# A ring of 12 weight slots, 12 weight units scaled after the routing tables, an even token load, a convolution split and the last tiles reordered

### Which function is being tuned?

```
wnorm = sqrt(sum over the 9-step window of x*x)
h = relu(tanh(conv(x) * where(wnorm < 1, 1, 1/(wnorm+eps))) + bias)
h = h + attention(layernorm(h))            # state = 0.9*state + 0.1*k v^T
# mixture of experts on xt = layernorm(h)
topw, sel = top_k(xt @ gate_w.T, 2);  topw = softmax(topw)
def kan_linear(x, base_w, spline_w, scaler):
    return silu(x) @ base_w.T + einsum('nic,oic->no', b_splines(x), spline_w * scaler[..., None])
for i in range(8):
    ey = kan_linear(kan_linear(xt, w1[i]) * kan_linear(xt, w2[i]), w3[i])
    out += gate(i) * ey
```

### What was edited?

- The ring has 12 slots in place of 8, and loads run 10 units ahead. Four units are scaled in each iteration, until 36 are done. Units 36 to 43 are scaled after the routing tables, ahead of the first tile's features, and 44 to 47 after the first tile step; their stores are issued there too, as are the loads of units 46 and 47.
- The token layout `xt` is padded from 125 to 128 rows.
- The input of group 1 is loaded ahead of the raw weights. The convolutions of the first two sequences of group 0 run ahead of the window-sum matmuls.
- At the end, `hidden` of the last tile comes ahead of `last_layer` of tile NT-4; ScalarE's list is reordered with it, and on VectorE `silu_mid` of the last tile moves behind `left_mid` of the one before.

```diff
-WPS = 5
-NWG = 48
-SLOTS = 8
-AHEAD = 6
+WPS = 4
+NWG = 36
+SLOTS = 12
+AHEAD = 10
...
-        xt = sb("xt", [L, B * C])
+        xt = sb("xt", [D, B * C])
...
             for part, (lo, hi) in enumerate(PARTS):
+                pe_conv(pe, 0, part)
                 pe.wait_ge(s["xsq_ready"], part + 1)
...
             sp.dma_start(wg[:], wgate).then_inc(n_ld, 16)
+            sp_group(sp, 1)
             held(sp)
...
             load_rows(2, 0)
+            for n in range(NWG, 44):
+                sp_unit(sp, n)
...
                     first_blocks(t)
+                if t == 1:
+                    for n in range(44, NWB):
+                        sp_unit(sp, n)
...
# TensorE
-            for t in range(NT - 2, NT):
-                last_layer(t - 3, (t - 3) % 2)
-                hidden(t, t % 2)
-            for t in range(NT - 3, NT):
+            last_layer(NT - 5, 1)
+            hidden(NT - 2, 0)
+            hidden(NT - 1, 1)
+            for t in range(NT - 4, NT):
                 last_layer(t, t % 2)
...
# ScalarE
             tile_step(NT - 2, 0)
-            tile_step(NT - 1, 1)
+            half_of_h2(NT - 2, 0)
+            squares_mid(NT - 3)
+            start_mid(NT - 2, 0)
             half_of_h2(NT - 1, 1)
             squares_mid(NT - 2)
+            gated(NT - 4, 0)
             start_mid(NT - 1, 1)
...
# VectorE, in each iteration
-                for i in range(4):
-                    dve_weight(dve, it, i)
+                dve_weight(dve, it, 0)
+                dve_weight(dve, it, 1)
...
                 dve_hot(dve, it - 2)
+                if it > 0:
+                    dve_weight(dve, it, 2)
                 dve_stats1(dve, it)
...
-                dve_weight(dve, it, 4)
+                if it == 0:
+                    dve_weight(dve, it, 2)
+                dve_weight(dve, it, 3)
...
+            for n in range(NWG, 44):
+                dve_unit(dve, n)
             cubes_in(0, 0)
             bases_in(0)
             left_in(0, 0)
             right_in(0, 0)
-            for t in range(4):
+            tile_step(0, 0)
+            for n in range(44, NWB):
+                dve_unit(dve, n)
+            for t in range(1, 4):
                 tile_step(t, t % 2)
...
             product(NT - 1, 1)
             cubes_mid(NT - 2)
-            silu_mid(NT - 1, 1)
             bases_mid(NT - 2)
             left_mid(NT - 2, 0)
+            silu_mid(NT - 1, 1)
             cut_mid(NT - 1)
             right_mid(NT - 2, 0)
```

More of the change, by code:

```diff
@@ L342, in unit, with dve_unit @@
             return w3, wst[n % SLOTS][:, BLK:RAW].unsqueeze(1).broadcast_to([D, NB, D])
[L344 to L348, removed]
+        def dve_unit(dve, n):
             dve.wait_ge(w_loaded[n % SLOTS], 16 * (n // SLOTS + 1))
@@ L352, in dve_weight @@
             nc.vector.tensor_tensor(to, w3, scaler, ALU.mult).then_inc(s["w_scaled_by_dve"], 1)
+        def dve_weight(dve, it, i):
+            if it * WPS + i < NWG:
+                dve_unit(dve, it * WPS + i)
         PARTS = ((0, EARLY), (EARLY, B))
@@ L361, in pe_setup @@
             for part, (lo, hi) in enumerate(PARTS):
+                pe_conv(pe, 0, part)
                 pe.wait_ge(s["xsq_ready"], part + 1)
-                pe.matmul(wsq_ps[part][:, lo:hi], const("band", L), xsq[:, lo:hi], start=True, stop=True
+                pe.matmul(wsq_ps[part][:, lo:hi], const("band", L), xsq[0:L, lo:hi], start=True, stop=True
                           ).then_inc(s["window_sums"], 1)
@@ L496, in act_squares @@
             for lo, hi in PARTS:
-                nc.scalar.activation(xt[:, lo * C:hi * C], xt[:, lo * C:hi * C], ACT.Square
+                nc.scalar.activation(xt[0:L, lo * C:hi * C], xt[0:L, lo * C:hi * C], ACT.Square
                                      ).then_inc(s["x_squared"], 1)
@@ L652, in dve_window_sums @@
                 dve.wait_ge(s["x_squared"], part + 1)
-                nc.vector.tensor_reduce(xsq[:, lo:hi], xt[:, lo * C:hi * C].rearrange("p (b c) -> p b c", c=C),
+                nc.vector.tensor_reduce(xsq[:, lo:hi], xt[0:L, lo * C:hi * C].rearrange("p (b c) -> p b c", c=C),
                                         AX.X, ALU.add).then_inc(s["xsq_ready"], 1)
@@ L942, in _ @@
             for it in range(NSTEP):
-                sp_group(sp, it + 1)
+                if it > 0:
+                    sp_group(sp, it + 1)
                 sp_h2(sp, it - 2)
@@ L1021, in _ @@
             for it in range(NSTEP):
-                pe_conv(pe, it, 0)
-                pe_conv(pe, it, 1)
+                if it > 0:
+                    pe_conv(pe, it, 0)
+                    pe_conv(pe, it, 1)
                 pe_conv(pe, it, 2)
@@ L1487 @@
     from concourse.bass_utils import run_bass_kernel_spmd
-    xtok = np.asarray(x).transpose(1, 0, 2).reshape(L, B * C)
+    xtok = np.zeros((D, B * C), np.asarray(x).dtype)
+    xtok[:L] = np.asarray(x).transpose(1, 0, 2).reshape(L, B * C)
     xt = np.asarray(x).transpose(2, 0, 1).reshape(C, B * L)
```

### Where does the old version spend its time?

One profiled execution on the slowest core, in us unless ns is written; L12 is line 12 of the kernel. 1 busy time (PEld: TensorE's weight loads), 2 busy tenths in 40 slices (PEclk: granted clock), 3 DMA queues, 4 the chain that ended last, 5 costly groups with the idle time before them and its releaser, 6 DMA issues.

```text
span 1018.8 us, 26634 instructions
## 1 busy us (share of the span) xinstructions
PE 934.3 (92%) x7954; PEld 910.3 (89%) x7954; DVE 857.1 (84%) x1821; ACT 627.4 (62%) x1467; POOL 265.3 (26%) x221
## 2 busy tenths in 40 slices
PE   1899883399999999999999999999999999999994
PEld 1677763399999999999999999999999999999994
DVE  2898887479888888888888888888888888888864
ACT  1343441486776667777777766677777777666741
POOL 2247777201121211222122112111112111122122
PEclk9997976599999999999999999999999999999997
DMA  6999999231000000100006686210000000000100
GB/s 194 347 386 383 371 374 338 64 96 38 11 11 10 10 11 10 13 13 10 10 10 196 188 253 193 57 12 10 13 11 10 10 10 10 10 10 10 11 6 8
DMA packets 57208, 95.33 MB, mean 94 GB/s; under 512 B 9245, under 2 KB 38909, under 8 KB 57053
## 3 DMA queue, kind: packets, MB, share of 16 engines
q1 hardware_dynamic: 42426, 86.54, 24.6%
q0 software_dynamic: 14752, 8.44, 6.2%
HBM read 267.38 MB, written 32.82 MB: 295 GB/s over the span
## 4 chain that ended last, share of the span: by engine, by line
PE 81%; DVE 7%; DMA 6%; POOL 3%; issue 2%; ACT 1%; SPq 0%; DVEq 0%; POOLq 0%
PE bank L1050 51%; PE bank L1062 26%; POOL routed L645 2%; DMA w_scaled<-wst 2%; DMA wst<-wraw 2%; DVE wst L352 1%; PE bank L380 1%; DMA wg<-wgate 1%; DMA routed<-rows,pos 1%; PE bank L1039 1%; DMA out<-ye,tag 0%; DVE st L715 0%; POOL rstd L617 0%; DVE feat_mid L1425 0%; PE bank L487 0%
## 5 line engine op out<-in xcount | busy, mean ns | idle before, releaser
L1050 PE MATMUL bank<-feat_in,wb 128*128 128x128 f32 x4752 | 543.2, 276 | 4.0 <-DVE feat_in L1385 4.0
L1050 PEld LDWEIGHTS bank<-feat_in,wb 128*128 128x128 f32 x4752 | 537.7, 193 | 4.3 <-DVE feat_in L1385 4.3
L1062 PE MATMUL bank<-wb,feat_mid 128*128 128x128 f32 x2376 | 278.8, 277 | 6.6 <-DVE feat_mid L1431 6.6
L1062 PEld LDWEIGHTS bank<-wb,feat_mid 128*128 128x128 f32 x2376 | 273.1, 194 | 7.0 <-DVE feat_mid L1431 7.0
L1232 POOL DMA_INDIRECT out<-ye,tag x66 | 124.6, 1888 | 479.9 <-ACT ye L1171 442.8
L1144 ACT ACTIVATE g<-bank 128x256 f32<-128x256 f32 x66 | 25.3, 383 | 232.7 <-PE bank L1050 232.7
L1425 DVE SCALAR_TENSOR_TENSOR feat_mid<-u_mid,p_mid 128x256 f32<-128x256 f32 x264 | 94.5, 421 | 2.3
L1112 ACT ACTIVATE dist_mid<-u_mid 128x256 f32<-128x256 f32 x264 | 87.5, 405 | 1.4 <-DVE u_mid L1393 1.4
L1240 POOL DMA_DIRECT2D tag<-routed x66 | 36.9, 559 | 187.9 <-DMA out<-ye,tag 176.8
L645 POOL DMA_INDIRECT routed<-rows,pos x64 | 79.4, 1241 | 23.4 <-issue 18.7
L1411 DVE TENSOR_TENSOR a_mid<-a_mid,m_mid 128x1024 f32<-128x1024 f32 x66 | 80.7, 1223 | 1.0 <-ACT a_mid L1162 1.0
(11 more groups left out here) (133 smaller groups left out, 944.0 us busy)
## 6 DMA issues: line engine op xcount, KB each, us to landing
wb<-w_scaled SPq DMA_DIRECT2D x390, 512.0 KB
wst<-wraw SPq DMA_DIRECT2D x48, 576.0 KB, 7.7
wb<-wbase SPq DMA_DIRECT2D x396, 64.0 KB
w_scaled<-wst SPq DMA_DIRECT2D x42, 512.0 KB, 9.6
xr<-routed SPq DMA_DIRECT2D x66, 64.0 KB, 1.9
xs<-x SPq DMA_DIRECT2D x8, 250.0 KB, 7.4
out<-h SPq DMA_DIRECT2D x8, 234.0 KB
tag<-routed POOLq DMA_DIRECT2D x66, 1.0 KB, 2.0
```

Source lines behind the costliest of these rows:

```text
L1050: mm = pe.matmul(hid_ps[p][k // 2][:, k % 2, :], wb[k][:, c, :], feat_in[p][:, c, :], start=(c == 0), stop=(c == KC - 1))
L1062: mm = pe.matmul(y_ps[p], feat_mid[p][:, c, f, :], wb[4 + f][:, c, :], start=(f == 0 and c == 0), stop=(f == 1 and c == KC - 1))
```

### How long did it take before?

| what | value |
|---|---|
| median of 3 runs | 1027.43 us (1021.97 to 1029.14) |
| the profiled execution | 1020.84 us, span 1018.8 us |
| granted TensorE clock, mean | 0.961 |
| busy: TensorE, VectorE, ScalarE, GpSimd | 92%, 84%, 62%, 26% |
| loads `wst<-wraw` | 48 of 576.0 KB |
| stores `w_scaled<-wst` | 42 of 512.0 KB |
| chain that ended last: L1050, L1062 (the experts' matmuls) | 51%, 26% |

### Faster or slower?

Change in run time: +0.52%.

The change made the kernel slower: 1028.95 us, median of 20 runs (1024.31 to 1033.79), beside 1022.56 us before (20 runs). The ratio is 1.0052, with a 95% interval of 1.0036 to 1.0068: by the ratio some 5 us, by the medians 6.4, clear of the noise but under 1%.

What follows compares the result with a forecast made beforehand. The first stage was taken as held by transfers and nearly as hard by VectorE. From 1027.4 us, 18 us less there (12 + 3 + 3.4) and 3.5 us more at the end gave about 1013 us, between 1004 and 1022.

Steps and rivals of the forecast that it cites:

- Eight units land in VectorE's idle 10.25 us ahead of the first tile and cost nothing.: Ahead of the first tile: eight late scalings, 9.8 us, fit in VectorE's idle 10.25 us and cost nothing.
- 12 us less from the 12 stores, 2 loads and 12 scalings together.: First stage: about 19 us of transfer and 14.6 us of VectorE scalings leave; GpSimd's loop limits the gain to 12 us.
- The start gives 3 + 3.4 = 6.4 us.: At the start: even token load shortens the parameter wait by 3 us, half the convolutions move into idle time, 3.4 us.
- The other four units fit in VectorE's next wait.: After the first eight late units: the remaining four of the twelve scalings fit in VectorE's next wait.
- The new tail costs 3.5 us.: Last tiles: the new order brings the features of NT-2 near 1003 in place of 999.45, 3.5 us more.
- The case that the prediction gave for the other side: GpSimd's loop sets the period, start gives 3 us, late units delay first tiles 4 us, end loses 7: 1035 us.

Runs made afterwards that it cites:

- the new start alone: Kernel before plus only the 128-row token layout, group 1's input loaded early and the first two convolutions ahead of the norms: 1013.66 us, ratio 0.9905.
- five executions: Profiles of the change, the change again and three edits of it, sharing one first-stage instruction list: last positions from 159.70 to 165.60 us.

### Why was the prediction wrong?

The prediction was 1013 us, from 1004 to 1022, with 70% on faster by over 1%; the change measured 1028.95 us against 1022.56, a ratio of 1.0052. The sum started from 1027.4 us, the median of three runs, which is 4.9 us over that of twenty; so the start value hid a part of the miss: 14.5 us less were forecast, and 6.4 us more came.

**The main cause of the outcome** is that the eight weight scalings put behind the routing tables run back to back on VectorE while GpSimd still issues the last group's scatters (the indirect transfers that put each token's row in its expert's place), and hold it up. One scatter took 9.98 us where its neighbours took 0.97, from 0.03 us after the first scaling began to 0.86 us after the last ended (168.50 to 178.48 us), with 0 GB/s of transfers in the last 6.5 us of it, and the first tile's rows came 9 us later for it. With the scalings alone moved behind the scatters, and nothing else, the kernel took 1019.73 us in place of 1028.36. The second cause is the reordered tail: with the old order of the last tiles alone put back it took 1023.47 us. The third is a slower start of the tiles, 3.5 us in the profile, where the late stores stand in the queue beside the tiles' loads. What the change gains, it gains at the start: the kernel before with the new start alone took 1013.66 us. One step after the other: the start gives -9.0 us, the units' part (ring, late scalings and their stores) put on top of it +9.8 (1013.66 to 1023.47 us, on different chips), and the tail on top of both +4.9. The price of the units' part hangs on that order: put alone into the kernel before, it cost 16.8 us, as the second group's input then stood behind ten weight loads and a convolution waited 6.21 us for it.

Point by point:

- *Eight units land in VectorE's idle 10.25 us ahead of the first tile and cost nothing.* This is the step that failed, with 9.0 us. The idle time was read as VectorE's alone; that it began beside the last two of eight scatters on the critical path, and that scatters lengthen beside scalings, was left out of the sum. The trace of before gave a warning, though not of the size: there one scaling, a small operation and four more scalings stretched three scatters to 1.72, 1.98 and 1.96 us in place of 0.98. VectorE's and GpSimd's timelines of the kernel before:

```profile
96.55 1.22 DVE L352 TENSOR_TENSOR wst<-wst 128x1024 f32<-128x1024 f32 x1
97.69 0.16 DVE L752 SCALAR_TENSOR_TENSOR shift<-mv,rstd 117x4 f32<-117x4 f32 x1
97.76 4.63 DVE L352 TENSOR_TENSOR wst<-wst 128x1024 f32<-128x1024 f32 x4
...
96.96 1.72 POOL L645 DMA_INDIRECT routed<-rows,pos  x1 [0.87 <-DVE pos L922]
98.99 1.98 POOL L645 DMA_INDIRECT routed<-rows,pos  x1 [0.30 <-issue]
101.27 1.96 POOL L645 DMA_INDIRECT routed<-rows,pos  x1 [0.30 <-issue]
```

- *12 us less from the 12 stores, 2 loads and 12 scalings together.* It was mis-sized. From the new start alone to the whole change the last positions came 165.42 - 159.70 = 5.7 us earlier in the best of five executions, and 3.1 us on the mean of the five (162.36). The step took the transfers and VectorE for the limit. But GpSimd's root of the norm came every 16.73 us before on the mean (59.75 to 143.41 in five steps) and every 15.57 after (52.91 to 130.78): its loop of eight scatters and two roots, with VectorE's positions between, closed in at once. The gain in it is the size of one held scatter. With the new start alone three scatters of a group were stretched by a scaling, and the shortest steps from group to group took 16.4 us; in the change two are, and they take 15.4. No run took the scalings away from beside these scatters, so this stays a reading of the traces. The transfer engines' busy share doesn't tell it: it was 0.98 to 0.99 after, at a tenth fewer bytes per microsecond.
- *The start gives 3 + 3.4 = 6.4 us.* The mechanism was right and the size a little low. With the even token load, put at 3 us by a guess, the parameters landed 7.7 us earlier (9.86 beside 17.59); the half of the convolutions that is left there takes 3.76 us where the whole took 6.86. With the start alone that was worth 7.5 us at the last positions and 9.0 us in the median.
- *The other four units fit in VectorE's next wait.* They do on VectorE, but their stores and the eight before them don't: 12 stores and 2 loads (7.5 MB) now stand in the queue while the tiles start, the first of them issued at 185.64 us because the list has them behind the first rows' loads. TensorE waited 1.21 us for a weight block's semaphore and 2.81 us for a row load, and this stretch took 3.5 us more than before. The prediction had delayed first tiles only as a case on the other side. With that row load put ahead of the last four stores, the stretch shrank by 1.3 us and the kernel took 1028.87 us beside 1028.36, no less.
- *The new tail costs 3.5 us.* This held: 4.2 us in the profile and 4.9 us by putting it back. `silu_mid`, VectorE's first write to the features of the second-last tile, waits for the last layer of tile NT-4 (NT is the number of tiles), which now comes 8 us later, and behind it in VectorE's list stand the features of NT-3, which TensorE needs at once.

The case that the prediction gave for the other side named GpSimd's loop, the late units and the tail, and had three of the four effects; it missed the held scatter, the largest, and its 1035 us came near the 1028.95 in part by luck, as it also counted 3 us for a start that gave 9.0 and 7 us for a tail that cost 4.9. The range of 1004 to 1022 us was too narrow for a change of four parts, of which one was costed at nothing without a row for it.

What the runs leave open: scalings behind the scatters and the old tail were not run together. Taken off the 1028.36 us of the change on the same chip, their two gains (8.6 and 4.9) would leave about 1015 us, an estimate; the new start alone reached 1013.66. So nothing here shows that the units' part gains anything once its harm is taken away.

### What carries over to other kernels?

An idle stretch of one engine isn't free for work until it is known what the others do beside it; look for rows where the two instructions have already met, and take the lengthening there as a lower bound. When a change has several parts, time each alone and on top of the others: here -9.0, +9.8 and +4.9 us hid in +0.5%, and the middle one was +16.8 without the first. Moving a matmul block ahead of another delays whoever waits for the block passed over, and everything behind that waiter in its engine's list.

### What did the runs show of the hardware?

**VectorE holds up GpSimd's indirect transfers.** A multiplication of two tensors in on-chip memory (128x1024 f32, 1.22 us alone), run eight times in 9.15 us without a break, held one indirect transfer on GpSimd for 9.98, 9.99, 9.99, 9.98 and 9.99 us in five profiles; with VectorE waiting in that time it took 0.98. The transfer ended 0.86 us after the last of the eight, so GpSimd got no turn between them. That isn't so everywhere: in the kernel before, one such multiplication, a small operation and four more in a row let three transfers pass, each 0.7 to 1.0 us longer. In the long case the transfer begins 0.03 us after the first multiplication (168.50 and 168.47 us), in the short one the first begins 0.41 us after one (96.96 and 96.55 us), and the second, at 98.99, about 0.1 us after one, an estimate from the even spacing of the four. What decides it stays open. The Trainium skill, "SBUF — State Buffer", section "Who interferes with whom", has a VectorE instruction with two inputs in that memory contend with a GpSimd instruction that reads it, and the loser block fully until the other ends. The trace agrees as to a full block, for as long as all eight together in one place and for about one at a time in the other. The same section tells of a probe in which `tensor_tensor` did not stall a DMA; here it held one, an indirect one that takes its row numbers from that memory, for 9.98 us, and the measurement decides for this kind. That it is the port was not tried apart: no run replaced the multiplication by one with a single input.

**125 rows load slowly.** The token load was 1000 KB over 125 partitions before and 1024 KB over 128 after. In the kernel before, the share of the transfer engines was 0.30 from 10 to 17 us, at 118 GB/s, while what was left of this load and of the loads issued behind it ran; ScalarE waited for it until 13.77 us, and until 5.86 us with 128 rows. No run changed the rows alone. The Trainium skill, "DMA: Bandwidth & Descriptors", section "Why a DMA increments its semaphore by 16 and not by 1", gives a transfer the largest number of engines up to 16 that divides its slowest dimension, which is 5 for 125 and 16 for 128. The trace agrees: 5 of 16 is 0.31, beside the share of 0.30.
